# Shared experts' weights split inside the second attention, first heads loaded ahead, normalising ahead of shifting

## The edit

The shared weights are loaded whole in the first round of the second attention, and split there, one slice of one weight in each of 24 units: GpSimd multiplies by the factor, ScalarE writes the high part, GpSimd the low part. The loops over rounds on GpSimd and ScalarE are written out for that attention. The first chunk's heads and reciprocals are loaded in its last round. In the logits stage the loads and the split of the shared weights are gone, the token load comes ahead of the second chunk's heads, and in a chunk's turn the normalising of the chunk before stands ahead of the shifting of this one.

```diff
@@ attend_pairs
+        def pieces_at(r, u):
+            if r >= 2 and pieces:
+                i = (r - 2) * SLOTS + u
+                return (i,) if i < len(pieces) else ()
+            return ()
...
                 for u in range(SLOTS):
                     step(R - 1, u, SLOTS - 1 - u, True)
+                    for dst, src in ahead[u:u + 1] if u + 1 < SLOTS else ahead[u:]:
+                        sp.dma_start(dst, src).then_inc(s_ahead, 16)
...
+                def piece_low(i):
+                    kind, k = pieces[i][0]
+                    pool.wait_ge(s_piece, i + 1)
+                    nc.gpsimd.tensor_tensor(pieces[i][2], kept[kind][:, k, :], pieces[i][1], ALU.subtract
+                                            ).then_inc(s_rest, 1)
+
+                def piece_times(i):
+                    kind, k = pieces[i][0]
+                    nc.gpsimd.tensor_scalar(kept[kind][:, k, :], kept[kind][:, k, :], WS, None, ALU.mult
+                                            ).then_inc(s_times, 1)
+
+                def unit_cuts(r, u, order):
+                    for i in order:
+                        kind, k = pieces[i][0]
+                        pool.wait_ge(s_kept[len(rows) * (k // (NCH // 2)) + kind], 16)
+                        piece_times(i)
+                    for n in range(NKEY):
+                        if n in cut_of:
+                            cut(r, u, n)
+                    for i in order:
+                        piece_low(i)
...
+                def piece_high(i):
+                    kind, k = pieces[i][0]
+                    act.wait_ge(s_times, i + 1)
+                    nc.scalar.activation(pieces[i][1], kept[kind][:, k, :], ACT.Copy).then_inc(s_piece, 1)
...
+                        if n == NKEY // 2:
+                            for i in order:
+                                piece_high(i)
@@ merge_route, SyncE
-                heads_in(0)
                 sp.dma_start(sm[:, :], SM[TOP:HEADS, LAST:N].rearrange("h (t n) -> h t n", n=SUMW)).then_inc(s_sm, 16)
                 sp.dma_start(bo[:, :], b_out.partition_broadcast(P)).then_inc(s_const, 16)
+                tokens_in(0)
                 heads_in(1)
-                tokens_in(0)
                 sp.dma_start(br[:, :], b_r.partition_broadcast(P)).then_inc(s_const, 16)
-                rows_in(0)
...
                     if valid(i + 1):
-                        rows_in(i + 1)
                         tokens_in(i + 1)
@@ merge_route, ScalarE
                 for i in range(NCH + 3):
                     for k in range(KD):
+                        if valid(i - 3):
+                            turned(i - 3, k)
                         if valid(i + 1):
                             high(i + 1, k)
-                        if valid(i - 3):
-                            turned(i - 3, k)
-                    if valid(i):
-                        rows_high(i)
-                        shifted(i)
+                        if k == 2 and valid(i - 1):
+                            root2(i - 1)
                     if valid(i - 1):
                         normal(i - 1)
+                    if valid(i):
+                        shifted(i)
@@ merge_route, VectorE
-                dve.wait_ge(s_const, 32)
+                dve.wait_ge(s_const, 16)
                 for i in range(NCH + 3):
                     for t in range(TPC):
                         if valid(i + 1):
                             scaled(i + 1, t)
                         if valid(i):
                             last = projected(i, t)
+                        if valid(i - 1) and t == 1:
+                            dve.wait_ge(s_X, i * TPC)
+                            for k in range(TPC):
+                                last2 = steps.did(nc.vector.bn_stats(st2[:, k, :], xr[:, (i - 1) % 2, k, :]))
+                            variance(last2, st2, tmp2, vb2, s_var2)
+                    if valid(i - 1):
+                        scale(i - 1, s_xf, s_sd2, sd2, rs2, tmp2, off2, s_rs2)
                     if valid(i):
                         variance(last, st, tmp, vb, s_var)
-                    if valid(i - 1):
-                        dve.wait_ge(s_X, i * TPC)
-                        for k in range(TPC):
-                            last = steps.did(nc.vector.bn_stats(st2[:, k, :], xr[:, (i - 1) % 2, k, :]))
-                    if valid(i):
                         scale(i, s_z, s_sd, sd, rs, tmp, off, s_rs)
-                    if valid(i - 1):
-                        variance(last, st2, tmp2, vb2, s_var2)
-                    if valid(i):
-                        for j in range(3):
-                            dve.wait_ge(s_wh, 3 * i + j + 1)
-                            nc.vector.scalar_tensor_tensor(WE[j][1][:, i, :], stage[:, j, :], WS, WE[j][0][:, i, :],
-                                                           ALU.mult, ALU.subtract).then_inc(s_wl, 1)
-                    if valid(i - 1):
-                        scale(i - 1, s_xf, s_sd2, sd2, rs2, tmp2, off2, s_rs2)
@@ merge_route, GpSimd
                 for i in range(NCH + 3):
                     if valid(i + 1):
                         low(i + 1)
+                    c = i - 1
+                    if valid(c):
+                        for k in range(TPC):
+                            pool.wait_ge(s_hi2, c * TPC + k + 1)
+                            nc.gpsimd.tensor_tensor(xn[:, c % 3, k, 1, :], xf[:, k, :], xn[:, c % 3, k, 0, :],
+                                                    ALU.subtract).then_inc(s_lo2, 1)
                     if valid(i):
                         pool.wait_ge(s_xr[i % 2], 16 * (i // 2 + 1))
                         for t in range(TPC):
                             pool.wait_ge(s_z, i * TPC + t + 1)
                             nc.gpsimd.tensor_tensor(xr[:, i % 2, t, :], xr[:, i % 2, t, :], y[:, i % 2, t, :], ALU.add
                                                     ).then_inc(s_X, 1)
...
```

More of the change, by code:

```diff
@@ L454, in rows_at, with attend_pairs @@
     return [(2, per * (n - NKEY // 2) + i) for i in range(2 * per)]
-def attend_pairs(nc, tag, exact, scale, identf, identb, mask_qk, QK, V, OT, SM, RS, weights):
+def attend_pairs(nc, tag, exact, scale, identf, identb, mask_qk, QK, V, OT, SM, RS, weights, rows, pieces, ahead):
     DT = F16 if exact else BF16
@@ L482, in attend_pairs @@
         s_weight = [a_.sem(f"weight{i}") for i in range(len(weights))]
+        kept = [a_.sb(f"kept{i}", src.shape, F32) for i, src in enumerate(rows)]
+        s_kept = [a_.sem(f"kept{i}") for i in range(2 * len(rows))]
+        s_ahead = a_.sem("ahead")
+        s_times = a_.sem("piece_times")
+        s_piece = a_.sem("piece_high")
+        s_rest = a_.sem("piece_low")
         s_high = a_.sem("weight_high")
@@ L556, in step, with rows_in @@
                             recips_out(r - 1)
+                def rows_in(i):
+                    kind, half = i % len(rows), i // len(rows)
+                    part = slice(NCH // 2 * half, NCH // 2 * (half + 1))
+                    sp.dma_start(kept[kind][:, part, :], rows[kind][:, part, :]).then_inc(s_kept[i], 16)
                 def half_batch(of, r):
@@ L581, in _ @@
                                      ).then_inc(s_weight[u], 16)
+                    if rows:
+                        rows_in(u)
+                        if u % 2 == 1:
+                            rows_in(SLOTS + u // 2)
                 with sp.Fori(1, R - 1) as r:
@@ L590, in _ @@
                 sp.wait_ge(s_rs, 16 * R)
+                if ahead:
+                    sp.wait_ge(s_ahead, 16 * len(ahead))
             @block.gpsimd
@@ L612, in cut @@
                                             pattern=[[0, 2], [1, P]], channel_multiplier=-1).then_inc(s_cut, 1)
[L614 to L618, removed]
+                def piece_low(i):
[17 more added lines that the diff above has]
+                        piece_low(i)
+                if pieces:
+                    for r in range(R):
+                        for u in range(SLOTS):
+                            unit_cuts(r, u, pieces_at(r, u))
+                    pool.wait_ge(s_rest, len(pieces))
+                else:
+                    with pool.Fori(0, R) as r:
+                        for u in range(SLOTS):
+                            unit_cuts(r, u, ())
             @block.tensor
@@ L723, in put_out, with step @@
                                          ).then_inc(s_of, 1)
-                def step(r, u, more):
+                def piece_high(i):
+                    kind, k = pieces[i][0]
+                    act.wait_ge(s_times, i + 1)
+                    nc.scalar.activation(pieces[i][1], kept[kind][:, k, :], ACT.Copy).then_inc(s_piece, 1)
+                def step(r, u, more, order=()):
                     for n in range(NKEY):
@@ L739, in weight_high @@
                     nc.scalar.activation(weights[i][1], staged[i][every], ACT.Copy, scale=WS).then_inc(s_high, 1)
-                with act.Fori(0, R - 1) as r:
```

(73 more changed lines are left out.)

## The computation

```python
x = x + _layernorm(_L0_attn_ref(_layernorm(x)...))
x = x + _layernorm(_L0_ffn_ref(_layernorm(x)...))
x = x + _layernorm(_L1_attn_ref(_layernorm(x)...))   # 16 heads of 32, out @ Wo + bo
x = x + _layernorm(_L1_ffn_ref(_layernorm(x)...))
...
# in _L1_ffn_ref: 64 routed experts and 2 shared ones
logits = flat @ Wr + router_bias
...
hs = jax.nn.silu(jnp.einsum('nd,sdh->nsh', flat, Sg)) * jnp.einsum('nd,sdh->nsh', flat, Su)
out = out + jnp.einsum('nsh,shd->nd', hs, Sd)
```

## The kernel as it stood

| | |
|---|---|
| profiled execution | 3241.19 us, its span 3239.5 us |
| busy share: TensorE, VectorE, ScalarE, GpSimd | 86%, 62%, 44%, 29% |
| second attention, 1900 to 1930 us: TensorE, VectorE, ScalarE, GpSimd busy | 29.02, 19.54, 16.27, 3.83 us |
| logits stage, 2260 to 2281 us: TensorE, VectorE, DMA share, rate | 1.86 us, 3.92 us, 0.99, 209 GB/s |
| logits stage, 2369 to 2391 us: TensorE, VectorE, ScalarE, GpSimd, DMA share | 14.46, 19.38, 16.06, 15.81 us, 0.79 |
| ScalarE in that stage, mean: shift and normalise (L1702, L1713), high part (L1721) | 802, 802 and 613 ns |
| GpSimd in that stage, mean: low parts (L1811, L1828), residual addition (L1822) | 1246, 1255 and 1567 ns |
| VectorE in that stage, mean: scaling (L1744), projection (L1752), statistics (L1755) | 1212, 679 and 694 ns |

### Profiler output for the unedited kernel

The page is one execution under the profiler, slowest core; times in us unless marked ns, Lnnn a source line. Parts: engine busy times, 40 slices in busy tenths (PEclk is TensorE's granted clock), DMA queues, the critical chain, the costliest instruction groups (busy, mean ns, idle before and its releaser), DMA issues. The chain is left out here.

```text
span 3239.5 us, 52232 instructions
## 1 busy us (share of the span) xinstructions
PE 2794.3 (86%) x16767; PEld 1307.2 (40%) x16808; DVE 2009.3 (62%) x4127; ACT 1434.5 (44%) x2102; POOL 932.3 (29%) x1108
## 2 busy tenths in 40 slices
PE   4669888849999999699989999997665999998898
PEld 2324444314444444344433333332233446665343
DVE  5668888844444443343266666664784786765885
ACT  3436666732222222134235555554465216764332
POOL 2432222222332323234211111111573003221762
PEclk8879999979999999899979999999787999999999
DMA  4222221121111100332342232222786018886642
GB/s 147 80 79 76 48 51 45 45 72 27 53 52 53 40 14 14 120 118 78 118 101 67 71 79 67 67 68 55 223 284 239 27 37 283 300 297 250 206 135 104
DMA packets 236778, 347.21 MB, mean 107 GB/s; under 512 B 97511, under 2 KB 131943, under 8 KB 228048
## 3 DMA queue, kind: packets, MB, share of 16 engines
q1 hardware_dynamic: 220256, 307.60, 30.6%
q0 software_dynamic: 15360, 30.26, 3.2%
q10 hardware_dynamic: 1008, 7.34, 0.6%
HBM read 242.78 MB, written 122.16 MB: 113 GB/s over the span
## 5 line engine op out<-in xcount | busy, mean ns | idle before, releaser
L756 DVE TENSOR_REDUCE b_mx<-b_pS 128x1 f32<-128x512 f32 (+3 forms) x1536 | 767.3, 551 | 228.3 <-PE b_pS L632 134.7
L714 ACT ACTIVATE b_pt<-b_pA 128x1024 bf16<-128x1024 f32 (+7 forms) x768 | 581.0, 811 | 472.0 <-PE b_pA L654 469.5
L632 PE MATMUL b_pS<-b_ks,b_qs 96*128 96x512 bf16 (+7 forms) x1536 | 482.8, 339 | 76.4 <-DMA b_vt<-v 35.0
L611 POOL TENSOR_SCALAR_AFFINE_SELECT b_pt<-b_pt 128x256 bf16<-128x256 bf16 (+1 forms) x512 | 207.6, 418 | 898.3 <-ACT b_pt L714 898.0
L668 PE MATMUL b_pO<-b_pt,b_vt 128*33 128x512 f32 (+7 forms) x2304 | 384.7, 441 | 3.4 <-POOL b_pt L611 3.0
L654 PE MATMUL b_pA<-b_qs,b_ks 97*128 97x512 f16 (+7 forms) x1536 | 373.3, 329 | 3.5 <-ACT b_pt L714 3.2
L2152 PE MATMUL m_pG<-m_xT,we 128*128 128x512 f16 x1536 | 344.1, 381 | 8.5 <-DMA m_xT<-xnt 8.5
L1263 PE MATMUL d_pG<-d_xT,Wg 128*128 128x512 bf16 x1382 | 310.3, 381 | 23.0 <-DVE d_xT L1425 21.3
L632 PEld LDWEIGHTS b_pS<-b_ks,b_qs 96*128 96x128 bf16 (+1 forms) x1536 | 149.2, 97 | 356.0 <-DVE b_mx L756 150.4
L1275 PE MATMUL d_pY<-Wd,d_hT 128*128 128x512 f16 x1056 | 232.8, 379 | 5.0 <-POOL d_hT L1356 5.0
L636 PE MATMUL b_pS<-identb,mask_qk 128*128 128x128 bf16 x1024 | 229.4, 225 | 0.0
(11 more groups left out here) (281 smaller groups left out, 3876.1 us busy)
## 6 DMA issues: line engine op xcount, KB each, us to landing
qk<-a_qk SPq DMA_DIRECT2D x24, 1024.0 KB
b_qs<-qk SPq DMA_DIRECT2D x128, 128.0 KB, 2.8
b_ks<-qk SPq DMA_DIRECT2D x128, 128.0 KB, 3.2
ot<-b_ot SPq DMA_DIRECT2D x128, 128.0 KB
m_ws<-in_L_ffn_Wg SPq DMA_DIRECT2D x64, 256.0 KB, 4.5
m_ws<-in_L_ffn_Wu SPq DMA_DIRECT2D x64, 256.0 KB, 4.7
m_ws<-in_L_ffn_Wd SPq DMA_DIRECT2D x64, 256.0 KB, 5.7
yb<-m_ye SPq DMA_DIRECT2D x64, 256.0 KB, 3.9
```

The lines of the kernel that those rows point to most:

```text
L611: nc.gpsimd.affine_select(out=diag, in_=diag, compare_op=ALU.is_ge, fill=0.0, base=0, pattern=[[0, 2], [1, P]], channel_multiplier=-1).the ...
L632: last = nc.tensor.matmul(pS[:, slot, 0:w], qs[u][0:KR, a, i * P:(i + 1) * P], ks[u][0:KR, a, half * CH:half * CH + w], start=True, stop=n ...
L714: nc.scalar.activation(pt[:, n % RINGP, :, 0:w], pA[:, n % 2, :, 0:w], ACT.Exp, scale=scale).then_inc(s_exp, 1)
L756: nc.vector.tensor_reduce(mx[:, half, a, i:i + 1], pS[:, idx % 3, 0:w], AX.X, ALU.max).then_inc(s_mx, 1)
```

## Forecast, written ahead of the run

Logits stage taken as bound by late second-chunk heads at its start, then VectorE's chunks, with a new loop after; attention by TensorE. 3241 - 13 - 12 + 2 = 3218 us, put at 3216 for possible extras; range 3196 to 3240.

## On the chip

The edit saved 0.63% of the run time.

The changed kernel takes 3221.03 us (median of four runs, 3215.76 to 3225.86) against 3241.39 us before: a ratio of 0.9937 with a 95% interval of 0.992 to 0.9954. That is 20.4 us less. The profile is of its slowest execution, 3225.86 us.

The account below looks back on a forecast made before the run.

Parts of the forecast that it names:

- The start, 13 us for the second chunk's heads, which land earlier: Start of the logits stage: with first heads and reciprocals resident, second chunk's heads land near 2273 instead of 2286; 13 us less.
- a new loop near 21 us: Logits chunks: normalising ahead of shifting makes a loop near 21 us, 1.8 us less a chunk, 12 us over seven.
- VectorE, busy for about 19 of 22.8 us, sets the chunk's length before: Logits chunks before: 22.8 us each, VectorE busy about 19, 4.04 of it the split; without it some 15.5 us needed.
- The attention, 2 us over 24 units: Second attention: GpSimd's two passes a unit, near 1.2 us each, between cuts 2.90 us apart; 2 us charged for 24 units.
- 2 put on for other causes: Whole kernel: a shorter loop or less DMA traffic in early chunks may add some, taking 3218 us to 3216.

## Afterwards

### Why it came out near the forecast, and where its steps missed

The kernel became 20.4 us faster. In what follows the last unit is the time between the attention's last two units' stores, the start runs from the attention's last store to the first residual addition of the logits stage, the seven chunks from the first run of additions to the last, and the drain from there to the next phase.

**The main causes are in the logits stage: the first chunk's heads are resident when it begins (about 9 us), and the weights' slices are neither loaded nor split in it (about 10 us in the chunks).** With the first heads loaded in the stage the kernel took 3228.2 us against 3221.0, and its start was 9.6 us longer. Leaving the slices out shortened seven chunks from 161.4 to 151.4 us in the new order, and from 159.0 to 146.7 us in the old one, though the latter pair differs in the resident heads too. Some 2 us more at the start go with a wait that the change moved, that for the router's bias (below), and the last unit of the attention takes 3.5 us of all this back.

**The new order brought nothing that can be measured.** (The old order is shifting ahead of normalising, put back in the changed kernel.) It costs 4.7 us in the chunks (151.4 against 146.7) and gives 3.6 back in the drain (31.4 against 35.1); with it and without it, it is 217.2 and 217.0 us from the attention's last store to the next phase, and the whole kernel takes 3221.0 and 3215.5 us, ratios to before whose intervals overlap (0.992 to 0.9954, and 0.9905 to 0.9943). So of the 10 to 12 us that the slices freed in the chunks, 7.6 are left in the changed kernel.

Point by point:

- *The start, 13 us for the second chunk's heads, which land earlier.* The start is 12.1 us shorter, 9.6 of it by the resident heads. But the forecast read one row wrongly: it took the second chunk's heads for what let VectorE go on at 2286.01, and the row names the router's bias. Those heads were in at 2283.4, and VectorE waited some 2.5 us more for the bias, which was issued behind the tokens. The change waits for the bias later: from the attention's last store to the second chunk's scaling it was 33.2 us before, 31.3 with that wait moved, the tokens ahead of the heads and the slices gone, but the first heads loaded in the stage, and 21.7 in the changed kernel. No run moves that wait by itself.
- *The chunks, a new loop near 21 us (additions, statistics, two projections, normalising, shift), 12 us less in seven.* The loop is there, link by link. Timelines of the changed kernel, VectorE, ScalarE and GpSimd, from the end of one run of additions (2359.14 and 5.86) to the next:

```profile
2365.11 2.45 DVE L1834 BATCH_NORM_STATS2 c_st<-c_xr 128x6 f32<-128x512 f32 x4
...
2373.26 0.48 DVE L1817 SCALAR_TENSOR_TENSOR c_off<-c_tmp,c_rs 128x4 f32<-128x4 f32 x1
...
2373.77 1.52 ACT L1762 ACTIVATE c_xf<-c_xr,c_off,c_rs 128x512 f32<-128x512 f32 x2 [1.29 <-DVE c_off L1817]
...
2379.54 2.93 ACT L1749 ACTIVATE c_y<-c_y,c_off,c_rs 128x512 f32<-128x512 f32 x4 [0.58 <-DVE c_off L1817]
```

  The statistics start within 0.2 us of the last addition, normalising within 0.1 us of its scale, the shift behind it, the next additions at 2380.56: 21.4 us against the 21 forecast. The step that failed is the sum over the chunks. It was 7.6 us and not 12, because two of the seven chunks take 23.8 us, 2.4 more each than the loop, and the loop itself is 0.4 us longer than forecast; only the last, at 18.4 us, is shorter. In the chunk from 2380.56 to 2404.34 VectorE waited 3.96 us for heads. SyncE's timeline shows when they had been issued, and VectorE's what came of it:

```profile
2365.02 0.34 SPq L1671 DMA_DIRECT2D x<-c_xr  x1
2365.41 0.43 SPq L1675 DMA_DIRECT2D xn<-c_xn  x1
2365.94 0.96 SPq L1652 DMA_DIRECT2D c_xr<-x  x1
2367.00 4.17 SPq L1642 DMA_DIRECT2D heads_at<-ot  x4
2371.21 2.46 SPq L1646 DMA_DIRECT2D heads_rb<-rs  x4
...
2383.81 1.03 DVE L1794 TENSOR_TENSOR heads_at<-heads_at,heads_rb 128x512 f32<-128x512 f32 x1 [3.96 <-DMA heads_rb<-rs]
```

  SyncE held the heads back until the additions were done and put 3 MB ahead of them (two stores and a load, of 1 MB each). With the heads issued ahead of the stores no chunk after the first took more than 21.4 us, and the seven took 147.6 us instead of 151.4.
- *VectorE, busy for about 19 of 22.8 us, sets the chunk's length before.* It was not VectorE's work alone that set it. With the old order and no split VectorE is busy for 16 us and the chunks take 20.3 to 22.5 us after the first. A loop from shift to shift through ScalarE, TensorE and VectorE bounds that order (21.5 us in the kernel with the old order, no split and the heads issued ahead of the stores, where VectorE waits for no transfer), and the split's 4.04 us lay largely beside ScalarE's shifting. ScalarE's timeline of the kernel before:

```profile
2363.65 2.93 ACT L1702 ACTIVATE c_y<-c_y,c_off,c_rs 128x512 f32<-128x512 f32 x4 [2.31 <-DVE c_off L1767]
...
2369.83 1.52 ACT L1713 ACTIVATE c_xf<-c_xr,c_off,c_rs 128x512 f32<-128x512 f32 x2 [3.06 <-DVE c_off L1767]
```

  From shift to normalising it is 6.18 us with the split, and 4.73 in the old order without: the split cost 1.45 us there, not 4. In four of the seven chunks before, GpSimd or VectorE also waited 3.2 to 6.2 us for tokens or heads; those chunks took 23.9, 23.3, 24.6 and 23.4 us, and in the old order without the slices 20.4, 22.2, 21.2 and 22.5. How much of that is the slices' transfers isn't separated.
- *The drain.* The forecast had no term for it. It is 5.1 us shorter in the changed kernel (36.5 to 31.4); with the old order alone put back it is 3.6 us longer again, and the new order alone made it 5.0 us shorter. With normalising ahead, GpSimd makes the low parts of the last chunk but one ahead of the last additions, and only the last chunk's are left to follow; before, both chunks' followed.
- *The attention, 2 us over 24 units.* The units cost nothing, as the passes of 1.16 and 1.49 us fit in the gap of 2.90 us (23 units took 432.6 us before and 432.7 after). But the last unit grew by 3.5 us, where by the timeline GpSimd's subtraction lay beside VectorE's split of Wo. With the split one round earlier it took 12.8 us again instead of 16.3.

So the forecast of 25 us (13 and 12, less 2, and 2 put on for other causes) came near 20.4 partly by luck, as its errors offset each other: the chunks were 4.4 us too good, the start 0.9 us too good and the attention 1.5 us too cheap, the 2 us for other causes had no term behind them, and the drain's 5.1 us were left out.

What stays open: how the 10 us of the slices part into their transfers and their split, and how much of the start the moved wait for the bias gave by itself.

### What to carry to other kernels

An engine that is busy for 19 of 22.8 us is not thereby the limit: follow one chunk from an instruction to its next occurrence over all engines, and see how much of the work to be taken out lies on that way; here 1.45 of 4 us did. After a change of order look for the new loop, and for the queue of loads: one that a store's wait holds back becomes late as soon as the rest is quicker. The first and the last chunk are separate terms, and here they were more than the steady part.

Work moved into another phase's gaps must fit in each of them, the last round with its extra work too. And where a row names what ended a wait, look for when the other loads behind that wait were in: here the heads had been in for some 2.5 us, and the bias, needed only chunks later, held the engine.

### What the runs showed of the hardware

GpSimd's subtraction took 1.16 us alone and 3.27 us where by the trace it started 0.03 us before VectorE's 2.23 us pass over two SBUF operands: nearly the sum of both. With the heads issued early it started 0.12 us ahead instead, and then it took 1.16 us and VectorE's pass 3.19. VectorE's scaling of two SBUF operands took 0.68 to 0.70 us with GpSimd idle and up to 1.66 beside it, while its projection, with one operand in PSUM, took 0.68 us in either case. In the kernel before, GpSimd's four additions took 6.39 us beside VectorE's split of a slice; in the old order without the split they took 4.95. The Trainium skill's page "SBUF — State Buffer", section "SBUF: two separate sides", says that such a VectorE pass and a GpSimd pass exclude each other for a whole instruction rather than share bandwidth; by that rule, the traces agree.

In the changed kernel with the old order and the heads issued early, TensorE's products after the wait of 4.79 us took 1.91 us for four, against 1.03 otherwise, as they ran at the lower level of its clock: the granted clock was 1.00 from 2354 to 2359 us, mostly the wait, and 0.66 from 2359 to 2364, in which both levels (1.2 and 2.4 GHz) occur; from 2360 to 2362 it was 0.50. So a wait in the middle of the loop cost time again behind it.
